# Splits of G and Wv in halves and in other rounds of the first pass of a linear-attention kernel

### Which function is being tuned?

```python
h = ln(x)
q, k, v = elu(h @ Wq) + 1, elu(h @ Wk) + 1, h @ Wv      # split into heads
k_sum = k.sum(axis=2)
kv = einsum('bhnd,bhne->bhde', k, v)
z = einsum('bhnd,bhd->bhn', q, k_sum)[..., None] + 1e-6
x = x + (einsum('bhnd,bhde->bhne', q, kv) / z) @ Wo + bo
y = square(relu(ln(x) @ W_fc.T)) @ W_proj.T
x = x + spikes(y) / 5      # how often a leaky membrane fires in 5 steps, a function of y alone
```

### Which lines change?

The high parts of G and Wv are made in halves of 512 columns, and stand ahead of K's negative part in ScalarE's round. Their rounds change (G's batch 2 keeps both halves in one round), as do those of their low parts. The early q tiles 1 and 3 come one round sooner, batch 0's M jobs and the halved K tiles one round later. Wv is loaded and shifted sooner, and the low parts of KV's three blocks stand behind the mark of xn in GpSimd's round.

```diff
--- before.py
+++ after.py
@@ -253,7 +253,7 @@
 
             return n + 2
 
-        HALVED_K = (58, 61)
+        HALVED_K = (59, 62)
 
         def k_elu_done(n):
 
@@ -306,13 +306,16 @@
 
         JOBS = [("three", 0), ("three", 1), *m_jobs(0), ("kv", B - 1, 0), *m_jobs(1), *m_jobs(2), *m_jobs(3)]
 
-        GUESTS = {22: ("q", 0), 28: ("q", 1), 36: ("q", 2), 44: ("q", 3),
-                  53: ("three", 0), 55: ("three", 1), 57: ("m", 0, 0), 60: ("m", 0, 1)}
+        GUESTS = {22: ("q", 0), 27: ("q", 1), 36: ("q", 2), 43: ("q", 3),
+                  53: ("three", 0), 55: ("three", 1), 58: ("m", 0, 0), 61: ("m", 0, 1)}
         KS_LOADS = {20: 0, 42: 1}
-        G_SPLITS = {24: (0, 0), 25: (0, 1), 34: (1, 0), 35: (1, 1), 50: (2, 0), 51: (2, 1)}
-        WV_SHIFTS = {42: 0, 43: 1}
-        WV_HI = {44: 0, 46: 1}
-        WV_LO = {46: 0, 47: 1}
+        G_HI = {24: [(0, 0, 0)], 25: [(0, 0, 1)], 26: [(0, 1, 0)], 27: [(0, 1, 1)],
+                34: [(1, 0, 0)], 35: [(1, 0, 1)], 38: [(1, 1, 0)], 39: [(1, 1, 1)],
+                50: [(2, 0, 0), (2, 0, 1)], 51: [(2, 1, 0), (2, 1, 1)]}
+        G_LO = {25: (0, 0), 28: (0, 1), 36: (1, 0), 42: (1, 1), 50: (2, 0), 51: (2, 1)}
+        WV_SHIFTS = {34: 0, 39: 1}
+        WV_HI = {40: (0, 0), 41: (0, 1), 42: (1, 0), 43: (1, 1)}
+        WV_LO = {43: 0, 45: 1}
         KV_SPLITS = {55: 0, 57: 1}
 
         def gT(b):
@@ -541,7 +544,7 @@
                 for piece in range(4):
                     LOADS[4 + 4 * i + piece] = ws
             for piece in range(4):
-                LOADS[30 + piece] = ("v",)
+                LOADS[16 + piece] = ("v",)
 
             def load_xT_early(n):
                 wait_past(sp, q_proj, n)
@@ -576,7 +579,7 @@
                     turn_weight(0, (n - 14) // 4, (n - 14) % 4, wfcT)
                 if 22 <= n < 30:
                     turn_weight(1, (n - 22) // 4, (n - 22) % 4, wpT)
-                if n == 38:
+                if n == 30:
                     sp.dma_start(wv_first, Wv_in[0, :].partition_broadcast(P)).then_inc(w_loaded["v"], 16)
                 if n > BT and n % BT == 2:
                     store_ks(n // BT - 1)
@@ -1017,16 +1020,18 @@
                     act.activation(gT(b)[:, 0, half * HALF:(half + 1) * HALF], acc[:, half, :],
                                    ACT.Copy, scale=G_SCALE).then_inc(g_copied[0], 1)
 
-            def g_hi_part(b, c2):
+            def g_hi_part(b, c2, half):
                 act.wait_ge(g_copied[c2], 2 * (b + 1))
                 if b == 2:
                     act.wait_ge(g_lo, 4)
                     act.wait_ge(ks_stored[1], 16)
-                act.activation(g16[:, b, HI, c2, :], gT(b)[:, c2, :], ACT.Copy).then_inc(g_hi, 1)
-
-            def wv_hi_part(c2):
+                cols = slice(half * HALF, (half + 1) * HALF)
+                act.activation(g16[:, b, HI, c2, cols], gT(b)[:, c2, cols], ACT.Copy).then_inc(g_hi, 1)
+
+            def wv_hi_part(c2, half):
                 act.wait_ge(wv_scaled, c2 + 1)
-                act.activation(wv16[:, HI, c2, :], wv[:, c2, :], ACT.Copy).then_inc(wv_hi, 1)
+                cols = slice(half * HALF, (half + 1) * HALF)
+                act.activation(wv16[:, HI, c2, cols], wv[:, c2, cols], ACT.Copy).then_inc(wv_hi, 1)
 
             def split_hi(w, i):
                 n, src, hi, _, scale = split_of(w, i)
@@ -1144,6 +1149,10 @@
                     m_hi_job(*which)
                 if n and live(n + 3):
                     seed_rstd(ln1, n + 3)
+                for piece in G_HI.get(n, ()):
+                    g_hi_part(*piece)
+                if n in WV_HI:
+                    wv_hi_part(*WV_HI[n])
                 if n + 1 in HALVED_K:
                     k_neg_exp_halves(n + 1)
                 elif live(n + 1):
@@ -1154,10 +1163,6 @@
                     q_hi_tile(q_guest(n, 9))
                 if n in KV_SPLITS:
                     three_hi_part(KV_SPLITS[n])
-                if n in G_SPLITS:
-                    g_hi_part(*G_SPLITS[n])
-                if n in WV_HI:
-                    wv_hi_part(WV_HI[n])
                 if n in SPLIT_AT:
                     split_hi(*SPLIT_AT[n])
 
@@ -1717,11 +1722,11 @@
                 pool.tensor_scalar(wv[:, c2, :], wv[:, c2, :], V_SCALE, None, ALU.mult).then_inc(wv_scaled, 1)
 
             def wv_lo_part(c2):
-                pool.wait_ge(wv_hi, c2 + 1)
+                pool.wait_ge(wv_hi, 2 * (c2 + 1))
                 pool.tensor_tensor(wv16[:, LO, c2, :], wv[:, c2, :], wv16[:, HI, c2, :], ALU.subtract).then_inc(wv_lo, 1)
 
             def g_lo_part(b, c2):
-                pool.wait_ge(g_hi, 2 * b + c2 + 1)
+                pool.wait_ge(g_hi, 4 * b + 2 * (c2 + 1))
                 pool.tensor_tensor(g16[:, b, LO, c2, :], gT(b)[:, c2, :], g16[:, b, HI, c2, :],
                                    ALU.subtract).then_inc(g_lo, 1)
 
@@ -1757,8 +1762,6 @@
             pool.wait_ge(unit_ready, 2)
             mark_xn(0)
             for n in range(TILES):
-                if n in KV_SPLITS:
-                    three_lo_part(KV_SPLITS[n])
                 pool.wait_ge(k_elu, k_elu_done(n))
                 if live(n + 1):
                     mark_xn(n + 1)
@@ -1768,8 +1771,10 @@
                     shift_wv(WV_SHIFTS[n])
                 if n in WV_LO:
                     wv_lo_part(WV_LO[n])
-                if n in G_SPLITS:
-                    g_lo_part(*G_SPLITS[n])
+                if n in G_LO:
+                    g_lo_part(*G_LO[n])
+                if n in KV_SPLITS:
+                    three_lo_part(KV_SPLITS[n])
                 for tile, at_n in Q_GUESTS.items():
                     if n - at_n in (4, 5):
                         normalise_q(tile, n - at_n - 4, 2)
```

### What did one profiled run look like?

How to read it: one execution, slowest core, us unless ns; L and a number is a source line. 1 busy time by engine, 2 the same in 40 slices (tenths; PEclk the granted TensorE clock), 3 DMA queues, 4 the chain that set the end, 5 groups by cost and what they waited for, 6 DMA issues and landing times.

```text
span 1029.6 us, 19241 instructions
## 1 busy us (share of the span) xinstructions
PE 1019.5 (99%) x6567; PEld 614.8 (60%) x6567; DVE 895.4 (87%) x1918; ACT 764.6 (74%) x1285; POOL 555.6 (54%) x432
## 2 busy tenths in 40 slices
PE   8999999999999999999999999999999999999998
PEld 4444444444444477776666666666666666667787
DVE  7889988887988789989899899989998999989875
ACT  8788877878787759676877777676767676777664
POOL 0000021315323059677687776878687877777835
PEclk9999999999999999999999999999999999999999
DMA  4545433534323245445455454445345444544431
GB/s 133 149 127 140 122 94 92 137 104 106 90 73 83 82 89 107 93 93 103 104 133 99 98 103 84 114 101 108 87 98 118 104 93 95 121 98 88 78 82 43
DMA packets 265320, 104.72 MB, mean 102 GB/s; under 512 B 219268, under 2 KB 262532, under 8 KB 265224
## 3 DMA queue, kind: packets, MB, share of 16 engines
q1 hardware_dynamic: 265080, 103.44, 45.0%
q10 hardware_dynamic: 144, 0.07, 0.0%
HBM read 34.23 MB, written 16.79 MB: 50 GB/s over the span
## 4 chain that ended last, share of the span: by engine, by line
PE 94%; DVE 2%; ACT 1%; DMA 1%; issue 1%; ACTq 0%; DVEq 0%
PE proj L695 30%; PE acc L876 16%; PE acc L742 14%; PE acc L851 8%; PE acc L903 8%; PE acc L919 4%; PE acc L860 4%; PE acc L853 4%; PE acc L905 4%; DMA xT<-xnat 1%; PE proj L784 1%; PE proj L768 0%; ACT feat L984 0%; ACT feat L1006 0%; DVE feat L1389 0%
## 5 line engine op out<-in xcount | busy, mean ns | idle before, releaser
L980 ACT ACTIVATE feat<-proj 128x1024 f32<-128x1024 f32 (+1 forms) x125 | 126.1, 1009 | 147.6 <-PE proj L695 146.5
L1788 POOL TENSOR_TENSOR h_qT<-h_f,h_qT 128x512 f16<-128x512 f32 x128 | 148.9, 1184 | 160.6 <-ACT h_qT L1199 160.5
L876 PE MATMUL acc<-xn2T,wfcT 128*128 128x256 f16 x1536 | 178.1, 273 | 0.0
L742 PE MATMUL acc<-feat,xnat 128*128 128x512 f16 x768 | 176.2, 379 | 1.0 <-ACT ks_all L1017 0.6
L695 PE MATMUL proj<-wk,xT 128*128 128x512 f16 x756 | 173.4, 379 | 1.6 <-DMA xT<-xnat 1.6
L876 PEld LDWEIGHTS acc<-xn2T,wfcT 128*128 128x128 f16 x1536 | 150.3, 98 | 29.0
L695 PE MATMUL proj<-wq,xT 128*128 128x512 f16 x720 | 165.3, 379 | 0.0
L1339 DVE SCALAR_TENSOR_TENSOR feat<-proj,feat 128x1024 f32<-128x1024 f32 (+1 forms) x125 | 148.9, 1191 | 15.3 <-ACT feat L984 13.7
L1732 POOL TENSOR_TENSOR feat<-feat,rz 128x1024 f32<-128x1024 f32 x60 | 146.2, 2436 | 8.9 <-DVE rz L1452 8.9
L984 ACT ACTIVATE feat<-feat,ln 128x1024 f32<-128x1024 f32 (+1 forms) x127 | 142.6, 1123 | 2.4
L1740 POOL TENSOR_TENSOR feat<-feat 128x1024 f16<-128x1024 f32 x60 | 129.2, 2153 | 3.4 <-ACT feat L1127 3.4
(11 more groups left out here) (136 smaller groups left out, 1573.5 us busy)
## 6 DMA issues: line engine op xcount, KB each, us to landing
x_t<-in_L_attn_x_dram SPq DMA_DIRECT2D x128, 128.0 KB, 2.3
xT_spill<-xT SPq DMA_DIRECT2D x64, 128.0 KB, 2.0
out_dram<-out_t SPq DMA_DIRECT2D x63, 128.0 KB, 2.1
xT<-xT_spill SPq DMA_DIRECT2D x60, 128.0 KB, 2.3
ks_all<-ks_rows SPq DMA_DIRECT2D x4, 512.0 KB, 3.7
h_qT<-feat SPq DMA_TRANSPOSE x120, 3.2
m_all<-in_L_attn_Wk_dram SPq DMA_DIRECT2D x4, 256.0 KB, 4.6
xT<-xnat SPq DMA_TRANSPOSE x64, 2.4
```

Of the source, the lines that this page charges most:

```text
L742: mm = pe.matmul(acc[:, c2 * 2 + half, :], xnat[:, n % 4, left, c2 * P:(c2 + 1) * P], feat16[:, n % 2, right, half * HALF:(half + 1) * HAL ...
L876: mm = pe.matmul(acc[:, 2 + g % 2, f % 2 * 2 * P:(f % 2 + 1) * 2 * P], wfcT[:, left, f * C2 + c2, :], xn2T[:, pair % 4, right * C2 + c2, : ...
L1788: pool.tensor_tensor(lo, h_f[:, k % 4, :], hi, ALU.subtract).then_inc(h_lo, 1)
```

### How long did it take before?

| | before |
|---|---|
| time, median of 3 (lowest to highest) | 1031.57 us (1031.28 to 1031.6) |
| the profiled execution: time, span | 1031.41 us, 1029.6 us |
| TensorE matmul busy | 1019.5 us (99%) |
| VectorE, ScalarE, GpSimd busy | 895.4, 764.6, 555.6 us |
| TensorE busy from 9 to 120 us | 111.00 us of 111 |
| TensorE busy from 370 to 1017 us | 647.00 us of 647 |

### What did the forecast say?

TensorE was taken to bound the kernel, busy 1019.5 us of a 1029.6 us span. 2.6 us of waits removed, 0.4 us kept or made new, 2.2 us net: 1031.57 - 2.2 = 1029.4 us, range 1028.8 to 1031.0 us.

### Did it help?

About level: a run takes 0.28% less time than it did.

| | before | after |
|---|---|---|
| median, nine runs each (lowest to highest) | 1031.71 us (1031.28 to 1032.54) | 1029.01 us (1028.82 to 1029.4) |
| ratio to before, 95% interval | | 0.9972 [0.9963, 0.9982] |
| profiled execution: time, span | 1031.41 us, 1029.6 us | 1029.01 us, 1027.2 us |

The account below looks back on a forecast made before the run.

Parts of the forecast that it names:

- The owners: First pass: each TensorE wait has a cause the diff touches: whole splits, early q's reduction, or halved key tile with KV splits.
- The ceiling: TensorE's waits in the first pass: at most 2.6 us, 0.25% of the time, can be won.
- 0.4 us kept or made new: Waits remaining or new, possibly some tenths in rounds 50 and 51 or where M lies nearer the pass's end: 0.4 us.
- The cheap place: ScalarE ahead of a key tile's negative part: 0.71 us idle, where half a split should take about 0.55 us.
- The strongest way to the other side: Whole splits in rounds 50 and 51 and M's later place: some 4 us new waits, 1033 us; slower by over 0.2%: 0.07.

### Why was the prediction right, and which of its terms were off?

**The main cause.** TensorE does the same work, and the first pass lost five groups of waits. Counted from start to start of its 512-column matmuls, 216 ns apart when nothing is late, the late steps there fell from 3.65 to 1.28 us, and TensorE's last group started 2.40 us sooner; the median went from 1031.71 to 1029.01 us. Three parts of the change free these waits, each mostly its own:

- Splitting G and Wv in other places took away 1.36 us, the steps of 0.78 us behind G's first split and 0.58 us behind Wv's second. With the splits and Wv's load changed alone both are gone, though new steps came and the kernel took 1031.48 us.
- Starting the early q tiles 1 and 3 a round sooner took away the waits at the two batch borders, 0.53 and 0.77 us. With this alone the kernel took 1030.59 us against 1032.03, the first border was clean and the second down to 0.26 us. The second border is shared: with the splits and Wv's load changed alone, and q 3 where it was, it fell to 0.21 us, since before the change its wait followed on Wv's second split.
- Moving M and the halved K tiles by a round took away 0.91 us. With this alone the kernel took 1030.88 us against 1032.03, and in the round of the KV blocks' high parts the key's high part came 1.84 us behind its negative part, not 3.41. The low parts of KV's blocks stood where they were before, so their move was not needed for it.

**The direction and the path were right, and so was the attribution in the main.** The prediction said that only TensorE's waits in the first pass could be won, named an owner for each, and forecast 1029.4 us. It measured 1029.01 us. The owners are borne out by the three parts made alone, but for the second border, which has two. What the prediction left out is the other half of the cause behind a whole split. It named the 1.05 us on ScalarE ahead of the key's high part; yet of the eight whole splits in the kernel before only two were followed by a step of over 0.1 us (0.78 and 0.58), and they are the two with VectorE's product of an early q, 1.22 us, ahead of the low part of xn in the next round.

**The ceiling was too low.** The prediction took the 2.6 us of idle time in the wait list as all that could be won. A matmul of 512 columns is recorded 379 ns long, but the next starts 216 ns after it, so each wait hides up to 163 ns under the matmul ahead; the wait shown as 0.61 us was 0.77 us. The steps come to 3.65 us. The Trainium skill, in "Perfetto Trace Analysis", section "Identifying the Most-Contended Engine", says that the busy share of matmuls is not a good measure of how close a kernel is to its limit, because pipelined matmul instructions look smaller in the trace. This trace agrees that it tells little, since busy time moved by 0.3 us (1019.5 to 1019.2) while the last group moved by 2.40; but here a record is longer than the spacing, 379 against 216 ns, and so hides waits.

**The term "0.4 us kept or made new" was too small, and looked in the wrong place.** It measured 1.28 us in steps. The prediction expected a new wait in rounds 50 and 51, where both halves of a part of G still stand together, or where M now lies; no step came in either. They came where moved work met other guests: 0.62 us near 263 us, where q 3 now has its product in the round after q 2's high part (every kernel with q 3 moved shows 0.61 to 0.62 us there, those without it none); 0.24 us near 233 us, in the rounds of Wv's second shift on GpSimd; and 0.42 us near 120 us. For the last, Wv's early load puts the key sums' row behind it in the sync engine's queue, and VectorE waits 0.3 us for that row; with Wv loaded in rounds 22 to 25 steps and wait are gone and the median is 1028.67 us, but the interval overlaps the change's, two kernels without the early load show about 0.2 us there too, and two executions with the early load have no wait for the row and steps of 0.19 and 0.23 us. That share stays open. The two mis-sized terms, 1.05 and 0.88 us off, nearly cancel: 3.65 - 1.28 = 2.37 where the prediction had 2.6 - 0.4 = 2.2. So the forecast's closeness to the measured time is in part luck.

**The cheap place was right, but not needed.** The prediction held that a half ahead of K's negative part would fit ScalarE's 0.71 us of idle time at about 0.55 us. It is recorded at 0.61 us and leaves 0.19 us idle, so it took 0.52. The Trainium skill, in "ScalarE: Activation LUTs", section "What ACT_TABLE_LOAD costs", gives 186 ns plus 0.833 ns for each column and an overlap of about 93 ns between neighbours, which makes an estimate of 0.61 us for 512 columns and 0.52 from start to start; the trace agrees with both. Yet with the halves behind the negative part the kernel took 1029.09 us, and with whole splits ahead of it 1029.17 us, against 1029.01 (0.9971, 0.9973 and 0.9972 of the kernel before). Behind the negative part a whole split holds the key's high part up by 0.94 us and a half one by 0.52, and the step behind G's first split fell from 0.78 to 0.12 us with the half; the whole split ahead cost no step there. Halving or the place, either alone was nearly enough.

**The strongest way to the other side did not happen.** The prediction's way to 1033 us was late tiles round after round, 4 us of them, from the splits in rounds 50 and 51 and M's later place; the new waits are single ones, 1.28 us, and none is there. Beside it, the parts depend on each other more than the prediction had it: with the splits and the load alone the kernel took 1031.48 us, a ratio of 0.9993 [0.9985, 1.0002], mainly because q 1's last low quarter and its second transpose then fall behind Wv's second shift, 1.11 us of late steps.

### What carries over to other kernels?

When the busiest engine waits only now and then, look for rounds in which two guests of different engines lie on the same chain one round apart; here about 1 us on ScalarE in one round and 1.2 us on VectorE in the next cost about 0.6 to 0.8 us, 1.12 in one trace, while the six whole splits with no such product in the next round cost at most 0.08. Moving one of the two to another round removed it, and so did filling ScalarE's idle time or halving the piece. After such a move look for the next pair, since the moved work meets others: q 3's move cost 0.62 us again. Count waits of a pipelined engine from start to start, not from its idle column.

### What was not expected of the hardware?

- The idle column of TensorE leaves out up to 163 ns of each wait (matmuls of 512 columns recorded at 379 ns, started 216 ns apart), and it shows nothing of a shorter one: the 0.24 us near 233 us are two steps of 0.06 and 0.18 us, and the list of waits has neither (of the second it could show 0.02 us).
- VectorE's operations are longer beside GpSimd's: the low part of xn is recorded at 0.89 us instead of 0.42 beside a low quarter of q, which took 1.72 instead of 0.67, and a 128x16 operation of q's sum took 0.73 instead of 0.17 us beside Wv's scaling. What they contend for these traces do not show.
- The sync engine's queue is a chain of its own: near the key sums' row an issue of a plain DMA is recorded at 0.42 to 0.61 us and one of a transpose at 1.2 us, 1.50 in one case; q 1's transpose took 2.05 us in the kernel with the splits and the load alone, and the next turn of xn started behind it, with a step of 0.42 us.
